# First attention stage: two key tiles per step, with other places for the V product and the transpositions

**Trace summary.** How to read it: one execution, slowest core, us unless ns; L and a number is a source line. 1 busy time by engine, 2 the same in 40 slices (tenths; PEclk the granted TensorE clock), 3 DMA queues, 4 the chain that set the end, 5 groups by cost and what they waited for, 6 DMA issues and landing times. The chain is left out here.

```text
span 2347.0 us, 35491 instructions
## 1 busy us (share of the span) xinstructions
PE 1795.9 (77%) x10196; PEld 773.8 (33%) x10196; DVE 1437.7 (61%) x2546; ACT 1107.1 (47%) x2198; POOL 413.0 (18%) x482
## 2 busy tenths in 40 slices
PE   3977999999999595468343799898898988747730
PEld 3951222222222495257321111222222221325730
DVE  5446666666650544835256767999999993283522
ACT  1532455555666252124110356888888887312310
POOL 1231000000000123067371000000000000007746
PEclk9986899999999797789665557999999997678975
DMA  4113111111000111336522000110101010003642
GB/s 175 34 51 94 28 28 28 27 28 26 15 1 7 41 34 32 124 90 163 124 71 44 17 17 17 23 25 20 28 16 32 16 23 1 19 1 102 159 90 63
DMA packets 87562, 113.38 MB, mean 48 GB/s; under 512 B 16609, under 2 KB 67041, under 8 KB 86706
## 3 DMA queue, kind: packets, MB, share of 16 engines
q1 hardware_dynamic: 74674, 86.12, 12.6%
q0 software_dynamic: 12800, 26.24, 6.0%
HBM read 72.26 MB, written 27.46 MB: 42 GB/s over the span
## 5 line engine op out<-in xcount | busy, mean ns | idle before, releaser
L515 DVE TENSOR_REDUCE a2s_half_max<-a2s_ps_m 128x1 f32<-128x1024 f32 x512 | 595.3, 1217 | 73.2 <-PE a2s_ps_m L369 70.7
L489 ACT ACTIVATE a2s_probs<-a2s_ps_s 128x512 f32<-128x512 f32 x1024 | 534.6, 602 | 221.0 <-PE a2s_ps_s L393 219.8
L515 DVE TENSOR_REDUCE a1s_half_max<-a1s_ps_m 128x1 f32<-128x1024 f32 x256 | 311.5, 1224 | 164.0 <-PE a1s_ps_m L369 163.2
L489 ACT ACTIVATE a1s_probs<-a1s_ps_s 128x512 f32<-128x512 f32 x512 | 294.6, 597 | 247.3 <-PE a1s_ps_s L393 239.2
L393 PE MATMUL a2s_ps_s<-a2s_sq,a2s_sk 26*128 26x512 f16 x1024 | 292.3, 427 | 39.5 <-ACT a2s_probs L489 38.0
L406 PE MATMUL a2s_ps_o<-a2s_probs,a2s_vh 128*32 128x512 f32 x2048 | 317.1, 695 | 1.1 <-ACT a2s_probs L489 0.7
L406 PE MATMUL a1s_ps_o<-a1s_probs,a1s_vh 128*64 128x512 f32 x1024 | 276.8, 619 | 0.4 <-ACT a1s_o_sb L495 0.2
L369 PE MATMUL a2s_ps_m<-a2s_mk,a2s_mq 32*128 32x512 f16 x1024 | 213.7, 435 | 64.5 <-DVE a2s_half_max L515 43.2
L393 PEld LDWEIGHTS a2s_ps_s<-a2s_sq,a2s_sk 26*128 26x128 f16 x1024 | 69.6, 93 | 390.9 <-ACT a2s_probs L489 376.2
L393 PE MATMUL a1s_ps_s<-a1s_sq,a1s_sk 98*128 98x512 f16 x512 | 191.5, 386 | 3.4 <-ACT a1s_probs L489 3.4
L369 PE MATMUL a1s_ps_m<-a1s_mk,a1s_mq 96*128 96x512 f16 x512 | 169.9, 417 | 15.0 <-DMA a1s_mk<-parts_k 8.4
(11 more groups left out here) (485 smaller groups left out, 2252.1 us busy)
## 6 DMA issues: line engine op xcount, KB each, us to landing
all_experts<-in_L_experts SPq DMA_DIRECT2D x1, 6144.0 KB, 20.6
m3g_x_in<-m3g_x_places SPq DMA_DIRECT2D x24, 256.0 KB
y_by_expert<-m3e_y SPq DMA_DIRECT2D x24, 256.0 KB, 3.4
m4g_x_in<-m4g_x_places SPq DMA_DIRECT2D x24, 256.0 KB, 3.9
y_by_expert<-m4e_y SPq DMA_DIRECT2D x24, 256.0 KB
all_experts<-in_L_w SPq DMA_DIRECT2D x1, 4104.0 KB
xn_rows<-all_xn SPq DMA_DIRECT2D x4, 1024.0 KB, 5.1
a2s_mq<-parts_q SPq DMA_DIRECT2D x128, 32.0 KB
```

What stands on the lines that cost most here:

```text
L489: act.activation(probs[:, q % SLOTS, :], ps_s[:, q % SBANKS, :], ACT.Exp, scale=scale).then_inc(exp_done, 1)
L515: dve.reduce_max(half_max[:, of, c // 2, c % 2:c % 2 + 1], ps_m[:, slot, :], AX.X).then_inc(m_used, 1)
```

**Starting point.**

| what | value |
|---|---|
| time, median of 3 runs | 2353.57 us (2338.97 to 2358.5) |
| the profiled execution | 2349.48 us, its span 2347.0 us |
| first attention's scores, `a1s_ps_s` (first to last start) | 250.7 to 752.1 us |
| granted TensorE clock, whole span | 0.85 |
| granted TensorE clock, 315 to 690 us | 1.00 |
| TensorE busy, whole span | 1795.9 us, 77% |
| `a1s` exponentials on ScalarE | 294.6 us, mean 597 ns |
| `a1s` maxima on VectorE | 311.5 us, mean 1224 ns |

**Task.**

```python
q = (x @ Wq.T).reshape(b, t, N_HEADS, HEAD_DIM)
kv_latent = x @ Wkv_down.T
k = (kv_latent @ Wk_up.T).reshape(b, t, N_HEADS, HEAD_DIM)
v = (kv_latent @ Wv_up.T).reshape(b, t, N_HEADS, HEAD_DIM)
scores = jnp.einsum('bqhd,bkhd->bhqk', q, k) * HEAD_DIM ** (-0.5)
attn = jax.nn.softmax(scores, axis=-1)
out = jnp.einsum('bhqk,bkhd->bqhd', attn, v)
return out.reshape(b, t, N_HEADS * HEAD_DIM) @ Wo.T
...
x = x + 0.5 * _L0_ffn_ref(_layernorm(x), ...)
x = x + _L0_attn_ref(_layernorm(x), ...)
x = x + 0.5 * _L0_ffn_ref(_layernorm(x), ...)
x = x + 0.5 * _L1_ffn_ref(_layernorm(x), ...)
x = x + _L1_attn_ref(_layernorm(x), ...)
x = x + 0.5 * _L1_ffn_ref(_layernorm(x), ...)
```

**Modification.** The shape gets B, the key tiles per step: as many as units, so 2 in the first attention and 1 in the second. The first attention then has 16 steps per head, each with four chunks and 2 turns, and `AHEAD` goes from 8 to 12. The code that the second attention used becomes that of both: three chunks with up to three turns after them, the V product of the step before, the fourth chunk; the maxima's transposition comes last in its step, behind the fourth chunk. A V product now takes two key tiles, eight records. The output's transposition of the first unit moves from step 18 of 32 to step 10 of 16. Nothing changes in the instructions of the second attention.

```diff
--- before.py
+++ after.py
@@ -85,8 +85,9 @@
         self.U = units
         self.G = NC4 // units
         self.W = P // self.G
-        self.STEPS = units * NT
-        self.CH = self.STEPS * self.G
+        self.B = units
+        self.STEPS = units * NT // self.B
+        self.CH = self.STEPS * self.B * self.G
         self.MPS = 32 // self.STEPS
 
         self.terms = [(0, 0), (0, 1), (1, 0)]
@@ -177,7 +178,8 @@
     H, HD, G, W, U, STEPS, CH = sh.H, sh.HD, sh.G, sh.W, sh.U, sh.STEPS, sh.CH
     MCH, SLOTS, SBANKS, SHIFT = 32, 8, 3, 3
     TURNS = MCH + 1 + U
-    AHEAD = 12 if sh.MPS == 2 else 8
+    AHEAD = 12
+    B, QS, UNIT_STEPS = sh.B, sh.B * sh.G, NT // sh.B
     LEAD = MCH + AHEAD + 1
     with ExitStack() as ctx:
         sc = Scope(nc, ctx, prefix)
@@ -222,7 +224,7 @@
         own_step = sc.sem("own_step")
         norm_step = sc.sem("norm_step")
         block = ctx.enter_context(nc.Block())
-        FREE_STEPS = SLOTS // G
+        FREE_STEPS = SLOTS // QS
 
 
 
@@ -231,7 +233,7 @@
         def round_turns(with_next, with_second):
             out = []
             for r in range(STEPS):
-                if U == 2 and r == NT + 2 - SHIFT:
+                if U == 2 and r == UNIT_STEPS + 2 - SHIFT:
                     out.append((r, "x", 0))
                 if r == STEPS - 1:
                     out.append((r, "x", U - 1))
@@ -395,16 +397,18 @@
 
             def probs_v(h, par, s):
 
-                kt = s % NT
-                pe.wait_ge(exp_done, h * CH + (SBANKS + G * (s + 1)))
-                if kt == 0:
-
-                    pe.wait_ge(o_copied, h * U + (s // NT + 1))
+                pe.wait_ge(exp_done, h * CH + (SBANKS + QS * (s + 1)))
+                if s % UNIT_STEPS == 0:
+
+                    pe.wait_ge(o_copied, h * U + (s // UNIT_STEPS + 1))
                 if s == 0:
                     pe.wait_ge(v_in, h + 1)
-                for g in range(G):
-                    last = pe.matmul(ps_o[g * W:(g + 1) * W, :], vh[par][:, kt, :], probs[:, (s * G + g) % SLOTS, :],
-                                     start=(kt == 0), stop=(kt == NT - 1))
+                for b in range(B):
+                    kt = s % UNIT_STEPS * B + b
+                    for g in range(G):
+                        last = pe.matmul(ps_o[g * W:(g + 1) * W, :], vh[par][:, kt, :],
+                                         probs[:, (s * QS + b * G + g) % SLOTS, :],
+                                         start=(kt == 0), stop=(kt == NT - 1))
                 last.then_inc(pv_done, 1)
 
             def step(h, par, s, between, before, loads_of, after_v=False):
@@ -415,27 +419,17 @@
                     pe.wait_ge(maxrow_in[par], loads_of * ROWS_LOAD)
 
                 between = list(between)
-                if sh.tiled:
-                    late = between[2:] if after_v else []
-                    early = between[:2] if after_v else between
-                    for g in range(G - 1):
-                        score_chunk(h, par, s * G + g)
-                        if g < len(early):
-                            early[g]()
-                    if before:
-                        probs_v(*before)
-                    score_chunk(h, par, s * G + G - 1)
-                    for turn_now in late:
-                        turn_now()
-                    return
-                for g in range(G):
-                    score_chunk(h, par, s * G + g)
-                    if between:
-                        between.pop(0)()
-                while between:
-                    between.pop(0)()
+                late = between[2:] if after_v else []
+                early = between[:2] if after_v else between
+                for q in range(QS - 1):
+                    score_chunk(h, par, s * QS + q)
+                    if q < len(early):
+                        early[q]()
                 if before:
                     probs_v(*before)
+                score_chunk(h, par, s * QS + QS - 1)
+                for turn_now in late:
+                    turn_now()
 
             pe.sem_inc(pv_done, FREE_STEPS)
             for c in range(MCH):
@@ -481,9 +475,9 @@
             act.reg_load(scale, exp_scale[0:1, 0:1].bitcast(I32))
 
             def exps(h, s):
-                for q in range(s * G, (s + 1) * G):
+                for q in range(s * QS, (s + 1) * QS):
                     act.wait_ge(s_done, h * CH + (q + 1))
-                    if q == s * G:
+                    if q == s * QS:
 
                         act.wait_ge(pv_done, h * STEPS + (s + 1))
                     act.activation(probs[:, q % SLOTS, :], ps_s[:, q % SBANKS, :], ACT.Exp,
@@ -491,13 +485,13 @@
 
             def copy_out(h, par, unit):
 
-                act.wait_ge(pv_done, h * STEPS + (FREE_STEPS + (unit + 1) * NT))
+                act.wait_ge(pv_done, h * STEPS + (FREE_STEPS + (unit + 1) * UNIT_STEPS))
                 act.copy(o_sb[unit if U == 2 else par][:, :], ps_o[:, :]).then_inc(o_copied, 1)
 
             def one(h, par, kind, loads):
                 for s in range(1, STEPS):
                     exps(h, s)
-                    if s == NT:
+                    if U == 2 and s == UNIT_STEPS:
                         copy_out(h, par, 0)
                 if kind != "last":
                     exps(h + 1, 0)
```

**After the run.** Run time went up by 4.1%.

| kernel | median of four, us | lowest to highest | ratio to before, 95% interval |
|---|---|---|---|
| before | 2347.11 | 2338.97 to 2358.5 | |
| changed | 2449.71 | 2435.44 to 2489.22 | 1.0413 [1.033, 1.0497] |

The ratio is taken over the fast runs, so it leaves out one execution of the changed kernel (2489.22 us) that ran in a slower state.

A forecast was written before the change was run, and what follows sets the result against it. The prediction took TensorE's own time per key tile to bound the first attention. Its terms, 31 - 4.7 + 1.8 - 2 = 26 us saved, with before taken as nearer 2350 us, gave 2326 us, between 2311 and 2341.

The forecast's parts named there:

- The sign: Whole kernel: predicted faster, 2326 us; chance of faster by over 1% 0.6.
- the sum: First attention: 31 us saved, less 4.7, plus 1.8, less 2, net 26 us.
- 0.15 us in the block: First attention's V product: eight records hold TensorE 1.87 us, against 2.02 us for two blocks of four.
- 0.09 us in one entry: First attention: entering the V product costs about 0.09 us over the stream; joining two steps saves one entry.
- 0.24 us per pair of key tiles: First attention: saving from joining two steps, for each of 128 pairs, 31 us, all on the path.
- a net of 26 us: First attention: saving left after the extra early turns, the matmuls given back and the output transpositions.
- four more turns ahead of the first score: First attention's start: VectorE sets the pace at 1.18 us each, adding 4.7 us; 1.8 us of matmuls returned later.
- back for output transpositions: First attention: steps with three turns leave VectorE less time between slot uses; 2 us allowed for 16 transpositions.
- about 1.8 us until their V product: First attention: last chunk's exponentials get three chunks and two turns, need some 1.1 us; no wait expected.
- The risk it named: First attention: slack fails with a two-step ring, each V product waits 0.5 us, adding 64 us; about 2390 us.
- the rivals: Whole kernel, other outcomes: within 1%, chance 0.37; slower by over 1%, chance 0.03, strongest way being V products waiting for exponentials.

**Why the prediction was wrong.**

**The sign: the prediction counted only the first attention.** The second attention's instructions were to stay as they are, and the sum had no term for it, so its time was taken to stay as well. Its instructions did stay, but their place in ScalarE's program did not, and that is the step that failed: its scores took 806.6 us instead of 702.8. The change takes 64 instructions out of ScalarE's program ahead of the second attention (a wait for the V product per four chunks, not per two), so that the loop of 294 instructions there begins at instruction 960 instead of 1024. With 64 instructions that do nothing put in ahead of this loop, which brings it back to 1024, the changed kernel took 2315.7 us, ratio 0.9896 [0.9835, 0.9957]; with the same 64 instructions in the kernel before, whose loop they bring to 1088, that kernel took 2454.9 us, ratio 1.0517 [1.045, 1.0584]. The placement of the loop is the main cause of the slowdown: it turns the result to either side with either version of the first attention.

**What the placement does.** At each of the loop's six jumps back ScalarE fetches its program again: 82 packets on instruction queue q14 in the whole kernel instead of 52, five more per jump. At the second jump it stood for 2.44 us and TensorE for 1.93 us. The Trainium skill, page "Runtime: NRT & Kernel Launch", section "Instruction fetch mechanics", says that a taken branch whose target is not in the engine's instruction window forces a fetch by DMA before it goes on; the trace agrees, with those 2.44 us and the packets beside them. The same section of the Trainium skill gives blocks of 16 KB. Here the packets of q14 are 8 KB (0.67 MB in 82), and starts at 960 and 1088, which lie 128 instructions apart, are both slow while 1024 is fast (2449.7, 2441.1 and 2315.7 us for the changed kernel). That fits a loop that touches three blocks of 128 instructions in one case and four in the others. The measurement decides for the 8 KB; that it is three and four blocks was only worked out and not shown, since where the program's first instruction lies within a block isn't seen in the trace.

**Why six stops of 2 us cost 104 us.** TensorE stood at the six jumps for 9.6 us in all, of the 103.8 us that the second attention's scores took longer. The rest is the clock. TensorE was at half of it for 458 us of that stage, before for 187 us. A head takes 60.9 us at half clock and 40.1 us at full, so an additional microsecond at half clock loses 0.34 us: 271 x 0.34 = 92 us, by this estimate. That leaves 12 us, near the 9.6 us of the stops themselves. That a stop of ScalarE brings the clock down was shown without a fetch. In the changed kernel with its loop put back, four copies on ScalarE at each iteration's end let TensorE idle 1.46 us; its clock fell at 1407.5 us from 2.4 to 1.2 GHz and stayed there for 119.5 us, where without the copies it stayed at full for the next 78.5 us. That kernel took 2475.5 us in one run, with 52 packets on q14. The Trainium skill, page "TensorE: Matmul & The Clock Gate", section "A second HAM failure mode: psum-queue depth-cycling", tells of short idles between groups of matmuls that make the clock go up and down; the second attention's trace agrees, with the 1.46 us and the fall behind it. Not all of the 271 us are the stops' for certain: 48 of them lie between 1441.8 us, where the clock had risen in the kernel before, and 1490.0 us, where it rose in the changed one, and the time of this first rise also differed between runs without any fetch (last section).

**The first attention: right where maxima are computed, wrong where they are not.** The prediction said that a V product of eight records saves 0.15 us in the block and 0.09 us in one entry against two of four, 0.24 us per pair of key tiles. Measured: 3.96 us became 3.70 us, 0.26. It expected a net of 26 us; the stage ended 13.1 us earlier. By parts:

| part | predicted | measured |
|---|---|---|
| four more turns ahead of the first score | +4.7 us | +4.7 us (first score at 250.7, then at 255.4) |
| the loop, three iterations of two heads | -23.1 us, and 1.5 us back for output transpositions | -18.6 us (389.3 to 370.7) |
| the last two heads | -9.5 us, and 0.5 us back for output transpositions | +0.8 us (114.5 to 115.3) |

The last row is the term that failed here. The prediction took the saving for all 128 pairs, but 22 of the 32 steps of the two last heads run without the maxima's matmuls, and there a pair took 3.27 us where the kernel before took 2 x 1.54 = 3.08. The prediction gave the exponentials of a step's last chunk about 1.8 us until their V product, against 1.1 us that they need. The need was right: 1.08 us from that chunk's start (705.40) to the start of the matmul that waited for its exponential (706.48). But this matmul is not the V product. It is the third chunk of the next step, which goes into the same PSUM bank (there are three for scores) and so waits for the same exponential, one matmul earlier. With two turns in between it starts 1.52 us after the last chunk (404.44 to 405.96) and nothing waits; without them TensorE stood 0.26 us per step, 4.6 us in 16 such waits over the last heads.

**The risk it named** (each V product waits 0.5 us for exponentials, 2390 us in all) did not come in that form: while maxima were computed TensorE waited for exponentials only at the start, at changes of head and behind jumps of the loop (4.5 us in eight waits from 255 to 620 us), and without them 0.26 us per step. The slowdown came by a way that was not among the rivals.

**What to carry to other kernels.**

When a change adds or removes instructions ahead of a hardware loop, look at that loop too, on each engine: a stop marked "issue" at the first instruction of an iteration, and more instruction packets in the page, mean that it is fetched anew, and moving its start by instructions that do nothing can undo it (here 64 of them, 2449.7 to 2315.7 us). In a stage where TensorE's clock has been seen to fall, price a stop by what the clock does after it and not by its length. When a saving rests on slack that other work gives, take the stretches without that work out of the count, and look for the first instruction that needs the result, be it only for a free buffer.

**What was not expected of the hardware.**

- In the second attention an idle time of TensorE of 1.4 to 1.9 us, once in some 80 to 120 us, was followed in most cases by half clock for 48 to 181 us. In the changed kernel TensorE was busy for 47.28 us of one such stretch of 51.20 us, from 1534.4 us.
- Not every such stop did this. The first attention's loop is fetched anew in both kernels, and in the kernel before TensorE stood there for as long, while the clock stayed full (busy for 371.61 of 375.00 us around it):

```profile
384.28 2.06 ACT L489 ACTIVATE a1s_probs<-a1s_ps_s 128x512 f32<-128x512 f32 x4 [3.25 <-issue]
...
384.94 0.39 PE L393 MATMUL a1s_ps_s<-a1s_sq,a1s_sk 98*128 98x512 f16 x1 [1.80 <-ACT a1s_probs L489]
```

```profile
315.00:690.00 375.00, 371.61 (x1529) 99.30 (x1527) 235.74 (x229) 220.22 (x381) 3.68 (x6) 1.00 0.09 24
```

- The same code at about the same time of its run left the half clock at different heads. In the second attention it rose at 1441.8 us in the kernel before and at 1383.7 us in that kernel with its loop moved; at 1363.5 us in the changed kernel with its loop put back, and at 1490.0 us in the changed kernel itself, though before the loop's first jump, at 1427 us, it had no fetch stop either. Some 20 us between the kernel before and the changed one with its loop put back come from that, and its cause stays open.
